# Another order of the attention stages on TensorE, ScalarE, VectorE and GpSimd, in both layers of a two-layer transformer

## The edit

The instructions stay the same ones. What differs is their order in each engine's list and how many turns lie between the stages of a tile. In layer 1 TensorE now runs the two halves of the scores around the weighted values (scores even, values, scores odd), and both halves of the query/key/value product of tile i at the end of turn i, with the transposed attention output between them. ScalarE reads out the probabilities and the transposed queries and keys one turn later than before. In layer 0 the query/key/value product of a tile comes one turn later, ahead of the transposes of x, and the scores stand around the weighted values there too. The waits of `vacated` follow the new order.

```diff
@@ -589,14 +589,14 @@
     def emit(i, u):
         if normed:
-            if within(i - 7, T):
-                add(i - 7, (u - 7) % TURN)
             if within(i, T):
                 low_x(i)
+            if within(i - 1, T):
+                rsqrt(i - 1)
             if within(i - 7, T):
                 factors(pool, res, s, i - 7)
-            if within(i - 1, T):
-                rsqrt(i - 1)
+            if within(i - 6, T):
+                add(i - 6, (u - 6) % TURN)
         else:
             if within(i, T):
                 low_x(i)
...
@@ -680,29 +680,25 @@
     def emit(i, u):
         if normed:
-            if within(i - 4, T):
-                largest(i - 4)
-                subtract(i - 4)
+            if within(i, T):
+                scaled_x(i)
             if within(i - 6, T):
                 low_o(i - 6)
-            if within(i, T):
-                scaled_x(i)
-            if within(i - 2, T):
-                normalised(i - 2, u % 2)
             if within(i - 1, T):
                 squares(i - 1)
-            if within(i - 7, T):
-                statistics(dve, res, s, bn, mv, idle_dve, 3, i - 7)
-            if within(i - 5, T):
-                averaged(i - 5, (u - 5) % TURN)
-            if within(i - 6, T):
-                update(i - 6, (u - 6) % TURN)
-        else:
+            if within(i - 3, T):
+                largest(i - 3)
             if within(i - 5, T):
                 averaged(i - 5, (u - 5) % TURN)
             if within(i - 3, T):
-                largest(i - 3)
                 subtract(i - 3)
+            if within(i - 7, T):
+                statistics(dve, res, s, bn, mv, idle_dve, 3, i - 7)
+            if within(i - 6, T):
+                update(i - 6, (u - 6) % TURN)
+            if within(i - 1, T):
+                normalised(i - 1, (u - 1) % 2)
+        else:
             if within(i - 6, T):
                 update(i - 6, (u - 6) % TURN)
                 statistics(dve, res, s, bn, mv, idle_dve, 3, i - 6)
...
@@ -710,6 +706,11 @@
                 scaled_x(i)
             if within(i - 5, T):
                 low_o(i - 5)
+            if within(i - 4, T):
+                averaged(i - 4, u)
+            if within(i - 2, T):
+                largest(i - 2)
+                subtract(i - 2)
     steps(dve, emit, FIRST, LAST, T - LAST + EXTRA, TURN)
 @block.scalar
...
@@ -799,47 +800,47 @@
     def emit(i, u):
         if normed:
-            if within(i - 2, T):
-                values(i - 2, (u - 2) % TURN)
+            if within(i, T):
+                normalise_x(i, u % 2)
             if within(i - 3, T):
                 queries_out(i - 3)
-            if within(i - 2, T):
-                unload(i - 2)
-            if within(i - 3, T):
-                keys_out(i - 3)
-            if within(i, T):
-                normalise_x(i, u % 2)
+            if within(i - 5, T):
+                probabilities_out(i - 5, 0)
+            if within(i - 4, T):
+                exp(i - 4)
             if within(i - 6, T):
                 split_o(i - 6)
-            if within(i - 4, T):
-                exp(i - 4)
             if within(i - 1, T):
                 square(i - 1)
             if within(i, T):
                 split_x(i)
+            if within(i - 1, T):
+                values(i - 1, (u - 1) % TURN)
+            if within(i - 2, T):
+                keys_out(i - 2)
+            if within(i - 4, T):
+                probabilities_out(i - 4, 1)
+            if within(i - 1, T):
+                unload(i - 1)
+        else:
             if within(i - 4, T):
                 probabilities_out(i - 4, 1)
                 probabilities_out(i - 4, 0)
-        else:
+            if within(i - 2, T):
+                queries_out(i - 2)
+            if within(i - 3, T):
+                exp(i - 3)
+            if within(i - 2, T):
+                keys_out(i - 2)
             if within(i, T):
                 normalise_x(i, u % 2)
             if within(i - 5, T):
                 split_o(i - 5)
-            if within(i - 3, T):
-                exp(i - 3)
             if within(i - 1, T):
                 slots(i - 1, (u - 1) % 2)
+                values(i - 1, (u - 1) % TURN)
             if within(i, T):
                 split_x(i)
-            if within(i - 3, T):
-                probabilities_out(i - 3, 1)
-            if within(i - 1, T):
-                keys_out(i - 1)
-                queries_out(i - 1)
-            if within(i - 3, T):
-                probabilities_out(i - 3, 0)
-            if within(i - 1, T):
-                values(i - 1, (u - 1) % TURN)
     steps(act, emit, FIRST, LAST, T - LAST + EXTRA, TURN)
 @block.tensor
...
@@ -940,65 +941,65 @@
     def emit(i, u):
         if normed:
+            if within(i - 5, T):
+                vacated(i, ("kTe", 1, 3), ("xs", 1, 1), ("prT1e", 1, 6))
+                probabilities_up(i - 5, 0)
+            if within(i - 3, T):
+                vacated(i, ("prT2e", 1, 5), ("olo", 1, 7), ("qTe", 1, 4))
+                queries_up(i - 3, (u - 3) % 2)
+            if within(i - 1, T):
+                qkv(i - 1, (u - 1) % 2, 1)
+            if within(i - 6, T):
+                vacated(i, ("qTe", 1, 3), ("prT2e", 1, 5), ("olo", 1, 7))
+                output_up(i - 6, u % 2)
+            if within(i - 1, T):
+                qkv(i - 1, (u - 1) % 2, 0)
             if within(i, T):
-                vacated(i, ("kTe", 1, 3), ("prT1e", 1, 5), ("xs", 1, 1))
+                vacated(i, ("prT1e", 1, 5), ("kTe", 1, 3), ("xs", 1, 1))
                 x_up(i, u % 2)
+            if within(i - 3, T):
+                scores_even(i - 3)
             if within(i - 5, T):
                 weighted(i - 5, (u - 5) % TURN)
+            if within(i - 3, T):
+                scores_odd(i - 3)
+            if within(i - 2, T):
+                vacated(i, ("xs", 1, 0), ("prT1e", 1, 5), ("kTe", 1, 3))
+                keys_up(i - 2, u % 2)
             if within(i - 4, T):
                 vacated(i, ("olo", 1, 6), ("qTe", 1, 3), ("prT2e", 1, 5))
                 probabilities_up(i - 4, 1)
-                vacated(i, ("xs", 1, 0), ("kTe", 1, 3), ("prT1e", 1, 5))
-                probabilities_up(i - 4, 0)
-            if within(i - 3, T):
-                scores_even(i - 3)
             if within(i - 6, T):
                 project(i - 6)
-            if within(i - 3, T):
-                scores_odd(i - 3)
-            if within(i - 2, T):
-                vacated(i, ("prT2e", 1, 4), ("olo", 1, 6), ("qTe", 1, 3))
-                queries_up(i - 2, u % 2)
-                vacated(i, ("prT1e", 1, 4), ("xs", 1, 0), ("kTe", 1, 3))
-                keys_up(i - 2, u % 2)
-            if within(i, T):
-                qkv(i, u % 2, 1)
-            if within(i - 5, T):
-                vacated(i, ("qTe", 1, 2), ("prT2e", 1, 4), ("olo", 1, 6))
-                output_up(i - 5, (u - 5) % 2)
-            if within(i, T):
-                qkv(i, u % 2, 0)
         else:
             if within(i, T):
-                vacated(i, ("prT1e", 1, 4), ("kTe", 1, 2), ("xs", 1, 1))
+                vacated(i, ("kTe", 1, 2), ("prT1e", 1, 4), ("xs", 1, 1))
                 x_up(i, u % 2)
-            if within(i - 1, T):
-                qkv(i - 1, (u - 1) % 2, 0)
+            if within(i - 2, T):
+                scores_even(i - 2)
             if within(i - 4, T):
                 weighted(i - 4, u)
-            if within(i - 1, T):
-                vacated(i, ("xs", 1, 0), ("prT1e", 1, 4), ("kTe", 1, 2))
-                keys_up(i - 1, (u - 1) % 2)
+            if within(i - 2, T):
+                scores_odd(i - 2)
             if within(i - 3, T):
                 vacated(i, ("olo", 1, 5), ("qTe", 1, 2), ("prT2e", 1, 4))
                 probabilities_up(i - 3, 1)
+                vacated(i, ("xs", 1, 0), ("kTe", 1, 2), ("prT1e", 1, 4))
+                probabilities_up(i - 3, 0)
             if within(i - 5, T):
                 project(i - 5)
             if within(i - 1, T):
                 vacated(i, ("prT2e", 1, 3), ("olo", 1, 5), ("qTe", 1, 2))
                 queries_up(i - 1, (u - 1) % 2)
-            if within(i - 3, T):
-                vacated(i, ("kTe", 1, 1), ("xs", 1, 0), ("prT1e", 1, 4))
-                probabilities_up(i - 3, 0)
+                vacated(i, ("prT1e", 1, 3), ("xs", 1, 0), ("kTe", 1, 2))
+                keys_up(i - 1, (u - 1) % 2)
             if within(i, T):
                 qkv(i, u % 2, 1)
-            if within(i - 1, T):
-                scores_even(i - 1)
             if within(i - 4, T):
                 vacated(i, ("qTe", 1, 1), ("prT2e", 1, 3), ("olo", 1, 5))
                 output_up(i - 4, u % 2)
-            if within(i - 1, T):
-                scores_odd(i - 1)
+            if within(i, T):
+                qkv(i, u % 2, 0)
     steps(pe, emit, FIRST, LAST, T - LAST + EXTRA, TURN)
```

## The computation

```python
def layer(x, c, ...):
    sh_msa, sc_msa, g_msa, sh_mlp, sc_mlp, g_mlp = split(silu(c) @ w_mod + b_mod, 6)
    xn = ln(x) * (1 + sc_msa) + sh_msa
    q, k, v = (xn @ w_qkv + b_qkv)            # 16 heads of 18
    q, k = ln(q, g_q), ln(k, g_k)             # layer 0 only
    o = softmax(q @ k.T * 18 ** -0.5) @ v
    x = x + g_msa * (o @ w_proj + b_proj)
    xn2 = ln(x) * (1 + sc_mlp) + sh_mlp
    return x + g_mlp * (gelu(xn2 @ w1 + b1) @ w2 + b2)
```

## Where the time went without the edit

| | us |
|---|---|
| median of 3 runs | 2912.69 (2909.61 to 2932.24) |
| profiled execution, own time | 2918.24 |
| its span | 2916.5 |
| TensorE matmul busy | 2607.1 (89%) |
| VectorE busy | 1523.9 (52%) |
| ScalarE busy | 1342.8 (46%) |
| GpSimd busy | 913.9 (31%) |

### One profiled run, no edit

One profiled execution on the slowest core, in us unless ns is written; L12 is line 12 of the kernel. 1 busy time (PEld: TensorE's weight loads), 2 busy tenths in 40 slices (PEclk: granted clock), 3 DMA queues, 4 the chain that ended last, 5 costly groups with the idle time before them and its releaser, 6 DMA issues. The chain is left out here.

```text
span 2916.5 us, 69132 instructions
## 1 busy us (share of the span) xinstructions
PE 2607.1 (89%) x23879; PEld 2247.8 (77%) x23879; DVE 1523.9 (52%) x3435; ACT 1342.8 (46%) x3112; POOL 913.9 (31%) x1973
## 2 busy tenths in 40 slices
PE   8699899998699999986888888888888878999998
PEld 5577777777498888875777777777777757999997
DVE  5477777777556666663333333333333344555555
ACT  1577777777533333324444444444444434333332
POOL 2355555555333343330111111111111122232322
PEclk9799999999799999996756565666666669999999
DMA  6000000000200010000000000000000011111110
GB/s 215 19 17 15 16 17 15 15 15 19 82 19 19 19 26 18 19 22 24 12 9 11 9 10 10 9 11 9 9 11 9 11 49 53 39 48 35 42 43 34
DMA packets 66266, 79.28 MB, mean 27 GB/s; under 512 B 7578, under 2 KB 62950, under 8 KB 66172
## 3 DMA queue, kind: packets, MB, share of 16 engines
q1 hardware_dynamic: 65596, 77.45, 9.2%
q10 hardware_dynamic: 576, 0.59, 0.1%
HBM read 63.86 MB, written 14.16 MB: 27 GB/s over the span
## 5 line engine op out<-in xcount | busy, mean ns | idle before, releaser
L1221 DVE CAST mg_h_hi<-mg_hid 128x512 fp32r<-128x512 f32 x288 | 143.4, 498 | 382.8 <-ACT mg_hid L1261 382.1
L1287 PE MATMUL mg_yp<-mlp_w_hi,mg_h_hi 128*128 128x288 f32 x1152 | 340.2, 295 | 0.0
L1288 PE MATMUL mg_yp<-mlp_w_lo,mg_h_hi 128*128 128x288 f32 x1152 | 340.1, 295 | 0.0
L1289 PE MATMUL mg_yp<-mlp_w_hi,mg_h_lo 128*128 128x288 f32 x1152 | 339.5, 295 | 0.0
L578 POOL TENSOR_TENSOR at_x_lo<-at_xs,at_x_hi 128x256 fp32r<-128x256 f32 x128 | 93.2, 728 | 725.4 <-ACT at_x_rest L738 725.4
L644 DVE TENSOR_TENSOR at_xs<-at_tp,adapt 128x384 f32<-128x384 f32 x128 | 71.4, 558 | 452.6 <-PE at_tp L853 452.1
L127 PE MATMUL at_qp<-att_wqkv_rest,at_x_rest 100*128 100x432 f32 x256 | 131.5, 514 | 191.3 <-ACT at_vals L747 119.1
L1261 ACT ACTIVATE mg_hid<-mg_hp 128x512 f32<-128x512 f32 x288 | 164.3, 589 | 227.7 <-PE mg_hp L1278 227.2
L1168 POOL TENSOR_TENSOR mg_x_lo<-mg_xs,mg_x_hi 128x256 fp32r<-128x256 f32 x128 | 94.6, 739 | 515.1 <-ACT mg_x_rest L1248 515.1
L937 PEld LDWEIGHTS at_sp<-at_kT,at_qT 18*64 18x64 f32 x8192 | 190.6, 173 | 79.9 <-issue 77.6
L1247 ACT ACTIVATE mg_x_hi<-mg_xs 128x256 fp32r<-128x256 f32 x128 | 53.5, 418 | 417.1 <-DVE mg_xs L1202 416.6
(11 more groups left out here) (175 smaller groups left out, 6448.1 us busy)
## 6 DMA issues: line engine op xcount, KB each, us to landing
at_gate<-gate SPq DMA_DIRECT2D x256, 72.0 KB, 2.6
mg_gate<-gate SPq DMA_DIRECT2D x64, 288.0 KB, 4.3
x<-in_x SPq DMA_DIRECT2D x8, 1152.0 KB, 13.3
out_x<-x SPq DMA_DIRECT2D x16, 576.0 KB, 3.1
att_wqkv_rest<-qkv_rows SPq DMA_DIRECT2D x256, 6.8 KB
mod_wm<-in_mod_w SPq DMA_DIRECT2D x4, 864.0 KB
mw_raw<-in_fc_w SPq DMA_DIRECT2D x6, 432.0 KB, 8.3
mw_raw<-in_fc_w SPq DMA_DIRECT2D x4, 576.0 KB, 5.0
```

The source lines that it names most:

```text
L1287: pe.matmul(dst, h_hi[:, r, cols], w2_hi[:, m, :], start=(m == 0), stop=False)
L1288: pe.matmul(dst, h_hi[:, r, cols], w2_lo[:, m, :], start=False, stop=False)
L1289: last = pe.matmul(dst, h_lo[:, r, cols], w2_hi[:, m, :], start=False, stop=(m == MT - 1))
```

## Expected

TensorE was taken to bound both attention stages, at a clock of 1.00 in layer 0 and 0.59 in layer 1. 2912.7 - 373 (layer 1 at layer 0's rate) - 55 (shorter waits) = 2485 us, range 2430 to 2580.

## Measured

New time over old: 0.8011, so faster.

The changed kernel takes 2340.32 us (median of 4 runs, 2335.54 to 2341.04) against 2915.07 us before (median of 4 runs; the three known at the forecast had 2912.69): 0.8011 of the time (95% interval 0.7986 to 0.8036).

A forecast was written before the change was run, and what follows sets the result against it.

The forecast's parts named there:

- The clock in layer 1: Layer 1 attention: the 1.9 us wait shrinks to at most layer 0's 1 us, and the full clock then holds.
- The rate that layer 1 reaches: Layer 1 attention, about 1400 to 2350 us: at layer 0's rate its 950 us become 577, a gain of 373 us.
- half of a wait of 1 us: Both layers' attention: the remaining wait of about 1 us a turn shrinks by about half, another 55 us over some 1200.
- The rival: Layer 0 falls to layer 1's clock, layer 1 keeps it; 650 us become about 1070, time near 3330; slower chance 0.08.

## Review

### Why the prediction was right in its direction and too small in its size

**Main cause.** Before, TensorE ran layer 1's attention at a granted clock of 0.59 to 0.66 (most of each turn at 1.2 GHz instead of 2.4), because it waited 1.9 us in every turn for ScalarE's copy of the values and then ran small blocks of scores between the halves of its product. The change takes the wait away; the clock is 1.00 and a turn takes 8.57 us instead of 16.66. Layer 1's attention gave 490 of the 578 us by which the profiled span became shorter. Moving the late copies on ScalarE alone, with TensorE's order left as it was, brought 409 of these 490 us, at the full clock in both layers, and a time of 2428 us; the other 80 came with the rest of the change.

**The clock in layer 1: forecast rightly, with too simple a reason.** The prediction held that a wait of 1.9 us a turn takes the clock and a wait of 1 us does not. The runs show a second condition. With the 1.9 us wait put back into the changed kernel the clock stayed at 0.96 and the time was 2500 us. When the scores were then put between the halves of the product that follows the wait, the clock was 0.63 and the time 2786 us. From the other side, with the wait kept in the kernel before and the product made whole behind it (the scores behind it, one half after the other), the clock was 0.93 and the time 2644 us. So the clock falls behind such a wait, and with the scores between the halves of the product it falls more often and stays low longer. In the kernel before it fell behind all of 53 waits and in the changed kernel with the wait and the scores between the halves behind 45 of 52. With the product whole behind the wait it fell behind 25 of 49 (in the order of before) and 15 of 57 (in the changed one). From the granted clock of these stretches of layer 1 (0.61 and 0.65; 0.93 and 0.96) an estimate of one fall's mean length is 13 us in the first two and 3.3 us in the other two. One of the two taken away is enough for a clock above 0.9; the change took away the wait, whose 1.9 us a turn were lost time besides.

The Trainium skill, "TensorE: Matmul & The Clock Gate", section "HAM oscillation — how this bites in real kernels", describes a loop in which a wait for a DMA of about 3 to 5 us in each pass throttles the engine again each time. The kernel before shows the same pattern with a shorter wait, at 0.59 with one wait of 1.9 us a turn; the runs with the same wait at 0.93 and 0.96 show that a wait of this length does not settle it by itself.

**The rate that layer 1 reaches: the step that failed.** The prediction carried layer 1 over to the speed that layer 0 had before (10.1 us a turn by the trace), a gain of 373 us, and let both layers save half of a wait of 1 us, another 55: 2485 us. That is some 9.6 us a turn; measured is 8.6 us in both layers. Over the 64 turns of a layer a difference of 1.0 us makes some 65 us, an estimate: about what layer 0 gave beyond its forecast (90 us against some 28) and most of what layer 1 gave beyond it (490 against some 400). Three things were left out of the sum. First, the waits vanished whole: in the changed kernel TensorE is busy for 200 of 200 us, and no matmul has a wait listed. Second, TensorE's own order saves time at the full clock. In layer 0 a turn takes 10.11 us before, 8.89 us with the waits removed on ScalarE alone and 8.60 us with the whole change, and the last 0.3 us a turn match the pauses that scores and values in one run of small blocks save (the rows stand below). The third is the length: the prediction counted 950 us of layer 1's attention, and the stage is 1091 us long.

**What the small blocks cost.** The idle time of TensorE's weight loads ahead of the scores, over the whole kernel, was this before and after:

```profile
  issue: 77.6, 249
```

```profile
  issue: 29.5, 129
```

The scores were entered from full-size work twice a turn and are now entered once. Part of the 77.6 us fell in layer 1 at the low clock. At the full clock the kernel with only the copies moved gives the comparison; its pauses in 300 to 500 us (layer 0) and in 1560 to 1760 us (layer 1) were:

```profile
PEld at_sp L936 <- issue: 7.6, 46, 0.2
PEld at_op L898 <- issue: 4.7, 22, 0.2
...
PEld at_sp L936 <- issue: 10.7, 42, 0.3
PEld at_op L898 <- issue: 5.9, 20, 0.3
```

The changed kernel has 4.9 us (23 pauses, all ahead of the scores) in each of these stretches. Per turn that is 0.55 us against 0.21 in layer 0 and 0.80 against 0.21 in layer 1. Splitting the values of layer 1 in three, so that TensorE goes over to small blocks two more times a turn, cost 0.59 us a turn and brought the time from 2340 to 2377 us, with the clock still at 1.00: 0.34 us are two more pauses, 0.26 us is the values' own blocks taking longer in three pieces. The Trainium skill, "TensorEngine Tiling (Array Packing)", section "Key Properties", says that changing the tiling mode drains the engine. A pause of 0.17 us at each further entry into the split values fits that; where scores give way to values, or values to full-size transposes, no pause is listed.

**The rival.** The prediction's way to a slower kernel rested on scores, values and scores in a row taking the clock away, or on a longer wait in layer 0. Neither came: with the small blocks in a row both layers hold 1.00.

**What stays open.** The runs do not say which property of the small blocks delays the clock's return, their width, the short pauses at their edges, or both, nor why the clock falls behind some of the waits and not behind others. In the run with the product made whole two things moved at once, the halves of the product and the two halves of the scores. In layer 1 the kernel with the late copies moved takes 9.65 us a turn; of the 1.08 us to the changed kernel, 0.4 is a wait for ScalarE's copy of the probabilities, and the pauses ahead of the small blocks come to some 0.6 (0.80 against 0.21, above); no run took them apart.

### What to carry to other kernels

Read the granted clock stage by stage beside the busy share: 91% busy at 0.59 was a stage at half its speed, and one copy at the wrong end of another engine's turn, with small blocks behind the wait for it, held it there. Where such a wait cannot be removed, try full-size matmuls right behind it: in this kernel the clock then came back early, and with small blocks scattered behind the wait it stayed low (2500 against 2786 us). And when a stage comes free, take the bound from the engine's own work in a turn without its waits, not from the rate of a sister stage that still waits.

### What the runs showed of the hardware that was not expected

- The same wait of 1.9 us leaves a granted clock of 0.96 or, with the scores between the halves of the product behind it, of 0.63; a turn then takes 11.16 or 15.96 us.
- With the product whole behind the wait the clock fell behind 15 of 57 waits and was back in some 3.5 us; with the scores between its halves it fell behind 45 of 52, and in the turn shown was back after 10 us.
- Each further entry into small blocks costs TensorE about 0.3 us at the full clock (0.59 us for two), of which 0.17 us is listed as a pause and some 0.13 us lies in the longer run of the values' own blocks.
